# Filler matmuls ahead of the first projections, and the order of tanh's two waits, in a decoder layer on eight cores

## What was changed

The nine fillers at the head of TensorE's program and the one between the first transposes and the first projections are taken out; the wait for the tile of zeros stays. The other fillers stay. In the step of ScalarE the two waits change places.

```diff
             def step(s, g):
                 k = g - s.first
+                wait(act, pe_rec, g + 1)
                 if g == 0 or g in RING_STEPS:
                     act.wait_ge(s_ring, ring_done(g))
-                wait(act, pe_rec, g + 1)
...
         def _(pe):
+            pe.wait_ge(s_warm, 1)
+
             def keep_warm(n, spare=ps_rec[1], add=False):
...
-            pe.wait_ge(s_warm, 1)
-            keep_warm(9 * WARM_N)
             pe.wait_ge(s_ident16, 1)
...
-            run(step, start=[(norm1_T, FIRST), (keep_warm, WARM_N)]
+            run(step, start=[(norm1_T, FIRST)]
                 + all_kvr(FIRST, 0) + all_kvr(FIRST, 1) + all_kvr(FIRST, 2)
```

## What the kernel has to compute

```python
# block 1: the projections of the normalised x and of x one token earlier
h = layernorm(x)
k, v, r = (mix(h, shifted(h)) @ W.T for W in (W_key, W_value, W_receptance))
x = x + (sigmoid(r) * wkv(k, v)) @ W_output.T     # wkv: a stable scan over the 128 tokens
# block 2: per token, strictly in order
for t in range(128):
    r_t = decay * r_t + ctx_t * ctx_t
    inp = (q_t * r_t) @ Wi.T + bi                 # q: layernorm of x
    gate = sigmoid(inp @ Wg.T + bg)
    state = tanh((gate * state + (1 - gate) * inp) @ A.T + inp @ Bm.T)
    out_t = state @ Wo.T + bo
# block 3: feed-forward, weights rounded to -1, 0, 1
```

## Baseline

| | before |
|---|---|
| time, median of 3 runs (lowest to highest) | 182.78 us (181.85 to 183.08) |
| the profiled execution: its own time | 181.87 us |
| the profiled execution: span of its slowest core, core 5 | 180.1 us |
| spans of cores 0 to 7 | 173.4, 173.3, 172.1, 173.3, 179.4, 180.1, 171.5, 172.9 us |
| mean granted TensorE clock of cores 0 to 7 | 1.0, 0.99, 1.0, 1.0, 0.83, 0.83, 1.0, 0.99 |
| busy on core 5: PE, PE weight load, DVE, ACT, POOL | 170.9, 133.6, 125.5, 82.1, 54.1 us |
| filler matmuls on core 5 (line 1067) | 256, 80.8 us busy |
| chain of waits on core 5 by engine | PE 83%, DVE 7%, ACT 3%, DMA 2% |
| its largest lines | L1067 27%, L1090 14%, L1132 12%, L1095 7% |

### One profiled run, no edit

The page is one execution under the profiler, slowest core; times in us unless marked ns, Lnnn a source line. Parts: engine busy times, 40 slices in busy tenths (PEclk is TensorE's granted clock), DMA queues, the critical chain, the costliest instruction groups (busy, mean ns, idle before and its releaser), DMA issues.

```text
span 180.1 us, 5769 instructions; the slowest of 8 cores (171.5 to 180.1 us)
## 1 busy us (share of the span) xinstructions
PE 170.9 (95%) x2288; PEld 133.6 (74%) x2288; DVE 125.5 (70%) x525; ACT 82.1 (46%) x293; POOL 54.1 (30%) x131
## 2 busy tenths in 40 slices
PE   7798789999999999989999999999999999999993
PEld 2496376986798988868998998769976667575541
DVE  4689365788776688999857698894665376745462
ACT  3444722765566777634245644223262333173421
POOL 4285102334136474762242662200222000002100
PEclk9998888888888888888888888888888888888899
DMA  5799940000000000000000000000000000000000
GB/s 95 255 319 329 329 166 0 5 0 5 0 4 2 4 4 2 4 0 4 0 5 0 4 0 5 32 0 4 2 4 2 4 29 4 0 4 31 4 0 29
DMA packets 3339, 7.59 MB, mean 42 GB/s; under 512 B 496, under 2 KB 1648, under 8 KB 2928
## 3 DMA queue, kind: packets, MB, share of 16 engines
q1 hardware_dynamic: 3312, 7.22, 12.8%
HBM read 6.69 MB, written 0.52 MB: 40 GB/s over the span
## 4 chain that ended last, share of the span: by engine, by line
PE 83%; DVE 7%; ACT 3%; DMA 2%; issue 1%; POOL 1%; SPq 0%; DVEq 0%; ACTq 0%
PE ps_rec L1067 27%; PE ps_rec L1090 14%; PE ps_a L1132 12%; PE ps_rec L1095 7%; PE ps_x L1108 5%; PE ps_rec L1182 4%; PE ps_gu L1224 4%; PE ps_f L1114 2%; PE ps_x L1246 2%; DMA wk<-in_wk 2%; PE ps_x L1114 2%; PE ps_gu L1233 1%; DVE st L837 1%; DVE rseg L784 1%; PE ps_x L1101 1%
## 5 line engine op out<-in xcount | busy, mean ns | idle before, releaser
L1067 PE MATMUL ps_rec<-warm 128*128 128x376 f16 (+1 forms) x256 | 80.8, 398 | 1.2 <-DVE warm L703 1.2
L543 ACT ACTIVATE ps_ring<-ps_rec 128x8 f32<-128x8 f32 x127 | 20.6, 163 | 68.1 <-PE ps_rec L1095 64.2
L1090 PEld LDWEIGHTS ps_rec<-gs_hi,a_hi 128*128 128x128 f16 x508 | 37.4, 97 | 14.6 <-DVE gs_hi L720 12.8
L1090 PE MATMUL ps_rec<-gs_hi,a_hi 128*128 128x4 f16 x508 | 43.0, 170 | 0.8 <-DVE gs_hi L720 0.8
L720 DVE SCALAR_TENSOR_TENSOR gs_hi<-tau,ps_ring 128x8 f16<-128x8 f32 x127 | 21.2, 167 | 29.7 <-ACT ps_ring L543 28.1
L1090 PE MATMUL ps_rec<-gs_hi,a_lo 128*128 128x4 f16 x508 | 41.3, 167 | 0.0
L1090 PEld LDWEIGHTS ps_rec<-gs_hi,a_lo 128*128 128x128 f16 x508 | 34.0, 100 | 1.4
L1067 PEld LDWEIGHTS ps_rec<-warm 128*128 128x128 f16 x256 | 23.4, 102 | 13.6 <-issue 11.1
L1095 PE MATMUL ps_rec<-gs_lo,a_hi 128*128 128x4 f16 x508 | 31.2, 167 | 0.0
L724 DVE TENSOR_TENSOR_SCAN gs_lo<-ps_ring,gs_hi 128x24 f16<-128x24 f32 x127 | 26.2, 206 | 4.3
L1095 PEld LDWEIGHTS ps_rec<-gs_lo,a_hi 128*128 128x128 f16 x508 | 22.0, 96 | 0.0
(11 more groups left out here) (174 smaller groups left out, 280.8 us busy)
## 6 DMA issues: line engine op xcount, KB each, us to landing
w_in<-in_gate SPq DMA_DIRECT2D x1, 1024.0 KB, 10.1
w_in<-in_up SPq DMA_DIRECT2D x1, 1024.0 KB, 12.4
w_in<-in_down SPq DMA_DIRECT2D x1, 1024.0 KB, 15.7
xin<-in_x SPq DMA_DIRECT2D x4, 128.0 KB, 10.4
cin<-in_ctx SPq DMA_DIRECT2D x1, 512.0 KB, 6.5
out<-ot SPq DMA_DIRECT2D x4, 128.0 KB, 1.7
wk<-in_wk SPq DMA_DIRECT2D x1, 256.0 KB, 4.1
wv<-in_wv SPq DMA_DIRECT2D x1, 256.0 KB, 4.3
```

The lines of the kernel that those rows point to most:

```text
L543: act.activation(state, halves(ps_rec[s.p], s)[:, :, k * B:(k + 1) * B], ACT.Tanh, scale=1.0 / PRE_SCALE).then_inc(s_state, 1)
L1067: pe.matmul(spare[:, 0:w], warm[:, 0:P], warm[:, 0:w], start=not add, stop=True, skip_group_check=add)
L1090: pe.matmul(out(m), w[:, k2, m * P:(m + 1) * P], gs_hi[q][:, :, k2, 2], start=False, stop=False, skip_group_check=True)
```

## Timing with the edit

Run time went down by 4.6%.

| | before | after |
|---|---|---|
| time, median of 4 runs each (lowest to highest) | 182.43 us (181.85 to 183.08) | 174.57 us (173.85 to 174.83) |
| ratio after / before, 95% interval | | 0.954 (0.949 to 0.959) |
| the profiled execution: time, span of the slowest core (core 5 both times) | 181.87, 180.1 us | 174.47, 172.7 us |
| spans of cores 0 to 7, after | | 172.1, 171.7, 172.4, 170.9, 171.2, 172.7, 172.5, 171.4 us |

The kernel became 4.6% faster. To read that number one has to know that in the profiled run of before two cores were held at a granted clock of 0.81 for most of the run (its other runs took as long), and in those of after none was; where the kernel before is not held, it takes about 175.5 us.

What follows compares the result with a forecast made beforehand. The slowest core, core 5, was taken as bound by TensorE at a granted clock of 0.81. The terms were 182.8 + 1.5 (slower projections for k) - 0.3, about 184 us, range 173.5 to 185.5 us.

Steps and rivals of the forecast that it cites:

- The clock of the slowest core, taken as given: Core 5, bound by TensorE from about 10 us on at a granted clock of 0.81; sum 182.8 + 1.5 - 0.3, about 184 us.
- The rival, that a gentler start spares all cores: Slowest core becomes one like core 0: 173.4 + 1.8 - 1.5, about 174 us; chance 0.42.
- Its sign: Before the change, of four cores that started slowly none was held at 0.81; of the four others two were.
- When the clock fell: Core 5's granted clock put at 0.81 from about 10 us on.
- The start at the low rate: First projections: every core starts as core 0 did, 16 matmuls for k take about 3.5 us, core 5 loses about 1.5.
- The swap on a core bound by latency: Tanh's waits in the recurrence: 0.07 us removed at some 34 steps, worth about 2.4 us.
- The swap on a held core: Tanh's waits on core 5: worth next to nothing, because fillers cover the delay.
- Slower, if the low rate lasted through v and r: First projections after k: slow rate continuing costs another 1.5 us, 186 us; chance of slower 0.20.

## Looking back

### Why the prediction was wrong

The main cause of the 4.6%: the ten early fillers let the first projections run on several cores at the 2.4 GHz level from about 7 us on, and on the chips where the kernel before takes 182 us this load of real numbers brought pairs of cores to a granted clock of 0.81 for most of the run. Call a run held when the mean clock of some core is below 0.84. On two such chips kernels with the early fillers and real numbers behind them were held in 16 of 18 runs (the kernel before in 13 of 14, the swap of waits alone in 3 of 4), kernels without them, and with nothing added, in 0 of 8 (the change in 4, the fillers taken out alone in 4). With the fillers in, but zeros in the first projections, 0 of 4 were held and the time was 175.27 us, against 182.40 us of the kernel before on that chip. So it is the load of real numbers that counts, and the fillers by what they bring forward: the changed kernel with 18 float32 matmuls on real numbers in place of its fillers between 14 and 22 us was held in 1 of 4 runs.

- **The clock of the slowest core, taken as given: the step that failed.** The prediction saw that core 5 is bound by TensorE at 0.81 and added and subtracted around that (182.8 + 1.5 - 0.3 = 184 us). It treated the 0.81 as a condition of the run. It was an effect of what the change removes: after the change core 5's mean clock was 0.998 in place of 0.83. That is worth 5.9 of its 7.4 us, the recurrence being 132.4 us long while held against 126.5 us on an unheld core of the same execution.
- **The rival, that a gentler start spares all cores, was the right one.** It was given 0.42, and faster as a whole 0.43: by these chances faster was likelier than the forecast of 184 us, within 1% of before, at 0.37. Its price, 173.4 + 1.8 - 1.5 = 173.7, put as 174 us, came close to 174.57; it took 1.5 us for the swap, not the 2.4 us worked out ahead of it, without a reason, and 1.6 us is what the swap alone measured. Its sign, that of four cores that began the projections at the low rate none was held and of four at the full rate two were, was right for the kernel but not core by core: with the swap alone, on the chip of short holds, core 5 began at the low rate and fell to 0.81 with core 4, and six cores that began at the full rate did not fall.
- **When the clock fell: read too early.** The prediction has core 5 at 0.81 from about 10 us on. The trace of before has the fall between 11 and 12 us on both held cores, 4 to 6 us into projections at the full rate, and so behind the very load whose start the change slows.
- **The start at the low rate: right, and small.** All cores were expected to need about 3.5 us for the 16 matmuls for k, and core 5 to lose 1.5 us by it; core 5 needed 3.59 in place of 2.04. On the chip where nothing is held for long, taking out the fillers alone cost 0.5% (176.38 against 175.5 us).
- **The swap on a core bound by latency: right in kind, too large.** 0.07 us at 34 steps was put at 2.4 us. The delay of tanh did shrink at these steps, from 0.10 to 0.04 us, but on the chip where nothing is held for long the swap alone brought 1.6 us (ratio 0.991, 0.988 to 0.994, of 175.5 us).
- **The swap on a held core: right.** "Next to nothing" was forecast, since fillers cover it there. The swap alone took 182.01 to 182.37 us in its held runs, the kernel before 182.09 to 183.23 us in its held runs on the same chip.
- **Slower, if the low rate lasted through v and r:** it did not; on core 0 it ended about 3.5 us after the projections began, as before.

What the change is worth without the hold was not timed directly. An estimate from its parts is 0.991 x 1.005 = 0.996, some 174.8 us where the kernel before takes 175.5.

The Trainium skill's page "TensorE: Matmul & The Clock Gate", section "Seeing it yourself", describes a peak-current limit that takes a whole die to 13/16 of the clock when a third core starts dense matmuls, holds it while the load lasts, and is not tripped by operands of zeros. The runs agree on the 0.81 (13/16 = 0.8125) and on the zeros. They differ on the die: in the profiled execution of before cores 4 and 5 had 0.83 and cores 6 and 7 of the same die 1.00 and 0.99. On the third core they are divided: in that execution the hold came on the die where three cores (4, 5, 6) began the projections at the full rate, not on that where one did; with the swap alone, on the chip of short holds, all four cores of the other die began so and stayed at 1.00. Nor did it last as the load did: 7 us in that run, some 160 us in the profiled execution of before, with the fillers of zeros running in both. What in the chip sets the limit, and that it is a current, no run here shows.

What stays open: why the hold lasted 7 to some 15 us on one chip and most of the run on others; why some executions with the fillers escape, though in the one escape with a trace only three cores began at the full rate; and which of the ten fillers count, since they were only taken out together. The long holds on the second and third chip are known by their mean clocks of about 0.83 alone; none of them left a trace.

### What to carry to other kernels

When some cores of a profile show a lower granted clock than others, do not add and subtract around it: look at what each core's TensorE, and its neighbour's, did in the microseconds before it fell, and ask whether the change touches that. Fillers that bring a core to the full level pay only if the burst of real matmuls behind them does not cost the clock afterwards; here they bought 0.5% and lost 4%. Before a time is quoted, look at the clocks of every core in every run, and repeat on another chip: the same kernel took 175.5 us on one and 182.4 us on another.

### What the runs showed of the hardware

- The hold comes by pairs of cores, 0 and 1, 2 and 3, 4 and 5, 6 and 7: in every run with a long hold both cores of a pair had a mean clock of 0.825 to 0.835, with one to all four pairs held.
- Its length differs by chip. In the swap alone core 4 was at 0.81 from 14 to 21 us and back at 1.00 with the fillers still in every step; in the first profile of before core 5 was at 0.81 from 12 us to about 172.8 us.
- Load and hold do not go together simply: on the chip of the short holds, real numbers through TensorE from 11 to 22 us brought all eight cores to 0.81, yet for 8 to 15 us only; on a chip of the long holds the same kernel was held in one run of four.
- The order of two waits ahead of one ScalarE instruction showed in its start: tanh began 0.09 to 0.10 us after its matmuls with the wait for them second, 0.03 to 0.04 us with it first, at 33 of the 34 steps with both waits on core 0; with that wait alone it was 0.03 to 0.04 us as a rule.
